# A four-layer graph network: last row panel kept in the ring between two passes, and rows of the column panels projected and normalized by pairs

## What was changed

Three things change. The row panel 7 that HOP1 reads last is not given back: its eight half-pair loads stay in the ring and serve all four PULL items of row 7, and its turned square (7, 7) stays in its turn tile for HOP2. HOP2 goes over the rows in another order, 7 and 4 first, three squares of row 4 ahead of (7, 7), and the turn tiles that are idle between the hops take loads. The rows of column panels are projected and normalized by pairs of panels (four times 1024 rows instead of eight times 512). With that, the `+ z` of layer 1 is added by a product of z with the identity, in place of VectorE raising the diagonal of the loaded squares.

```diff
-ROW_ORDER = {HOP1: range(PANELS), HOP2: (0, 7, 1, 6, 2, 5, 3, 4), CHEB1: range(PANELS - 1, -1, -1),
+ROW_ORDER = {HOP1: range(PANELS), HOP2: (7, 4, 0, 5, 1, 6, 2, 3), CHEB1: range(PANELS - 1, -1, -1),
...
+    if stage == HOP2 and i == 4:
+        return list(range(i, PANELS))
...
-HOP2_LIST = squares(HOP2)
+HOP2_LIST = squares(HOP2)[1:PANELS - 4] + squares(HOP2)[:1] + squares(HOP2)[PANELS - 4:]
+LAST_ROWS_AT = 1
...
-PULL_AFTER = {0: 7, 7: 7, 1: 6, 6: 7, 2: 6, 5: 7, 3: 6}
+PULL_AFTER = {7: 4, 4: 7, 0: 7, 5: 7, 1: 6, 6: 7, 2: 7}
...
-EARLY_SUMS = {0: 7, 1: 6}
+EARLY_SUMS = {7: 4, 1: 6}
...
-    return [(PULL, i, c) for c in range(QUARTERS - 1, i // 2 - 1, -1)]
+    return [(PULL, i, c) for c in range(QUARTERS - 1, (i // 2 if i < PANELS - 1 else 0) - 1, -1)]
...
-    return [(COLUMN, c, r) for r in range(PANELS - 1, 2 * c + 1, -1)]
+    return [(COLUMN, c, r) for r in range(PANELS - 2, 2 * c + 1, -1)]
...
-Y2_ORDER = (6, 5, 4, 3, 2, 1, 0, 7)
+Y2_ORDER = (3, 2, 1, 0)
+SAME = (PANELS - 1, PANELS - 1)
...
     if stage == PULL:
-        return halves(PULL, i, c)
+        return halves(HOP1 if i == PANELS - 1 else PULL, i, c)
+    if item == (HOP2,) + SAME:
+        return []
...
     for square in LOAD_LIST:
         slots = range(SLOTS if square[0] >= COLUMN else RING)
         s = min(slots, key=lambda s: gone[s])
+        if square[0] == HOP2:
+            t = min(between, key=lambda t: between[t][0])
+            if between[t][0] < gone[s] and LOAD_LAST[square][0] < TURN_AT[next_turn[t]]:
+                loads[RING + t] += 1
+                slot[square], count[square], after[square] = RING + t, loads[RING + t], between[t][1]
+                between[t] = LOAD_LAST[square][0], square
+                held[next_turn[t]] = square
+                continue
...
+            def own_rows(i, bank):
+                for b in range(PB):
+                    pe.matmul(bank[side(i), b * P:(b + 1) * P], z[:, i * PB + b, :], ident[:, :], start=False, stop=False)
...
-            pull_column(column_pulls(1)[:-1])
-            pull_row(ROW_ORDER[HOP2][-1])
-            pull_column(column_pulls(1)[-1:])
-            pulled_rows(6)
-            pull_column(column_pulls(0)[:1])
-            pulled_rows(5)
-            pull_column(column_pulls(0)[1:3])
-            pulled_rows(4)
-            pull_column(column_pulls(0)[3:5])
+            hop2_rows(ROW_ORDER[HOP2][-1])
+            for j in late_pulls():
+                pull_row(j)
+            pull_column(column_pulls(1))
+            pull_row(ROW_ORDER[HOP2][-1])
+            pull_column(column_pulls(0)[:2])
             pulled_rows(3)
-            pull_column(column_pulls(0)[5:])
+            pull_column(column_pulls(0)[2:3])
+            pulled_rows(2)
             below_rows(6)
+            pull_column(column_pulls(0)[3:])
+            pulled_rows(1)
             below_rows(5)
-            pulled_rows(2)
             below_rows(4)
+            pulled_rows(0)
             swap(0)
-            pulled_rows(1)
             below_rows(3, (1, 2))
-            pulled_rows(0)
             below_rows(2, (3, 4, 5))
-            pulled_rows(7)
...
-            def norm_pulled(k):
-                dve.wait_ge(rows_filled, ROWS_NO["pulled", k] + 1)
-                need(dve, y2_ready, Y2_ORDER.index(k))
-                work = work_of(PB)
...
+            def norm_pulled(c):
+                dve.wait_ge(rows_filled, ROWS_NO["pulled", c] + 1)
+                need(dve, y2_ready, Y2_ORDER.index(c))
+                count = 2 * PB
+                blocks = slice(c * count, (c + 1) * count)
+                work = work_of(count, wide_spare)
...
+                link(dve.tensor_tensor(work, work, for_all(0, count), ALU.add))
+                link(dve.scalar_tensor_tensor(work, work, 0.0, y1[:, blocks, :], ALU.max, ALU.add))
+                norm(count, y2[:, blocks, :], wide_spare).then_inc(y2_ready, 1)
```

More of the change, by code:

```diff
@@ L160, in sequence @@
             seq += pulls(i)
+    seq += column_pulls(2)
     for i in late_pulls():
         seq += pulls(i)
-    seq += column_pulls(2) + column_pulls(1)[:-1] + pulls(ROW_ORDER[HOP2][-1]) + column_pulls(1)[-1:]
-    seq += column_pulls(0) + belows(6) + belows(5) + belows(4) + belows(3) + belows(2) + belows(1) + belows(0)
+    seq += column_pulls(1) + pulls(ROW_ORDER[HOP2][-1])
+    seq += column_pulls(0)[:3] + belows(6) + column_pulls(0)[3:] + belows(5) + belows(4)
+    seq += belows(3) + belows(2) + belows(1) + belows(0)
     return seq + squares(CHEB1) + squares(CHEB2) + CHEB3_LIST
@@ L224, in load_times @@
 def load_times():
-    first, last, before = {}, {}, -1
+    first, last, turn_at, before = {}, {}, {}, -1
     for place, item in enumerate(SEQUENCE):
@@ L230, in load_times @@
         if item in TURN_NO:
-            at = before - 0.5
+            at = turn_at[item] = before - 0.5
         if item not in PULL_NO:
@@ L237, in load_times @@
                 last[square] = at, item
-    return first, last
-LOAD_FIRST, LOAD_LAST = load_times()
+    return first, last, turn_at
+LOAD_FIRST, LOAD_LAST, TURN_AT = load_times()
 LOAD_LIST = sorted(LOAD_FIRST, key=lambda s: LOAD_FIRST[s])
@@ L249, in places @@
 def places():
-    slot, count, after = {}, {}, {}
+    slot, count, after, held = {}, {}, {}, {}
     holder = [None] * SLOTS
@@ L255, in places @@
     gone = [-2] * RING + [None] * TILES
+    between, next_turn = {}, {}
     for square in TURN_LIST:
-        holder[RING + tile_slot(square)] = ("tile", square)
-        gone[RING + tile_slot(square)] = SEQUENCE.index(square)
+        t = tile_slot(square)
+        holder[RING + t] = ("tile", square)
+        gone[RING + t] = SEQUENCE.index(square)
+        if square[0] == HOP1:
+            between[t] = gone[RING + t], ("tile", square)
+        else:
+            next_turn.setdefault(t, square)
+    t = tile_slot((HOP1,) + SAME)
+    held[next_turn[t]] = (HOP2,) + SAME
+    del between[t]
     for square in LOAD_LIST:
@@ L266, in places @@
         gone[s] = LOAD_LAST[square][0]
-    return slot, count, after
-SLOT, LOADS, AFTER = places()
+    return slot, count, after, held
+SLOT, LOADS, AFTER, HELD = places()
 def turn_banks():
@@ L306, in is_far @@
 def is_far(stage, i, k):
-    return is_fused(stage, i, k) or stage == CHEB3 and ROW_ORDER[CHEB3].index(i) % 2 == 1
+    return is_fused(stage, i, k) or stage == HOP2 and i == 4 or stage == CHEB3 and ROW_ORDER[CHEB3].index(i) % 2 == 1
 def sum_order():
@@ L346, in bank_order @@
     for p, (_, i, k) in enumerate(HOP2_LIST):
-        if p == 0:
+        if p == LAST_ROWS_AT:
             rows.append(("hop1", PANELS - 1))
@@ L352, in bank_order @@
     rows.append(("hop2", ROW_ORDER[HOP2][-1]))
-    rows += [("pulled", k) for k in Y2_ORDER]
+    rows += [("pulled", c) for c in Y2_ORDER]
     for i in ROW_ORDER[CHEB1]:
@@ L494, in build @@
         z_ready = sem("z_ready")
-        diagonal_raised = sem("diagonal_raised")
         pull_joined = sem("pull_joined")
@@ L575, in lying @@
                 return slot_of(SLOT[square])[:, m, :]
+            if stage == PULL and i == PANELS - 1:
+                stage = HOP1
             start = SLOT[PULL if stage == HOP2 else stage, i, k // 2, m // 2] * TILE + (2 * (m % 2) + k % 2) * PANEL
@@ L579, in tile_of @@
         def tile_of(square):
+            if square == (HOP2,) + SAME:
+                square = (HOP1,) + SAME
             return slot_of(RING + tile_slot(square) if square in TURN_NO else SLOT[square])
@@ L738, in _ @@
             pool.wait_ge(cuts_named, PANELS)
-            pool.wait_ge(y2_ready, PANELS)
+            pool.wait_ge(y2_ready, QUARTERS)
             for b in range(BLOCKS):
@@ L784, in await_tile @@
                 if square not in TURN_NO:
-                    have(square)
+                    for load in loads_of(square):
+                        have(load)
                 else:
@@ L841, in pull_row @@
                     n, bank = SENT_NO[item], bank_of(item)
-                    if item == pulls(i)[-1]:
-                        pe.wait_ge(diagonal_raised, ROW_ORDER[HOP2].index(i) + 1)
                     if n == 0:
@@ L853, in pull_row @@
                                             start=(m == 0), stop=(m == PB - 1))
+                        if m == 0 and item[2] == i // 2:
+                            own_rows(i, bank)
                     ins.then_inc(pulled, 1)
@@ L859, in pull_column @@
                     _, c, r = item
-                    if r == PANELS - 1:
+                    if r == PANELS - 2:
                         pe.wait_ge(evacuated, PB * len(TURN_LIST))
@@ L868, in pull_column @@
                             ins = pe.matmul(bank_of(item)[side(k), :], z[:, r * PB + m, :], lying((COLUMN, r, k), m),
-                                            start=(r == PANELS - 1 and m == 0), stop=(r == 2 * c + 2 and m == PB - 1))
+                                            start=(r == PANELS - 2 and m == 0), stop=(r == 2 * c + 2 and m == PB - 1))
                     ins.then_inc(pulled, 1)
```

(61 more changed lines are left out.)

## The computation

```python
for k in range(2):                       # layer 0: two hops
    x = tanh(concatenate([adj @ x, x], axis=1) @ W[k])

deg = adj.sum(axis=0) + 1.0              # layer 1: the transposed matrix
dinv = where(deg > 0, rsqrt(deg), 0.0)
z = dinv[:, None] * (x @ W)
out = relu(dinv[:, None] * (adj.T @ z + z) + b)

terms = [x, adj @ x]                     # layer 2: Chebyshev, three passes
terms.append(2.0 * (adj @ terms[-1]) - terms[-2])   # twice
out = einsum('kni,kio->no', stack(terms), weight)

# layer 3: attention over all rows (here settled by one leading neighbour)
# between the layers: x = layernorm(x + layer(x))
```

## Where the time went without the edit

| what | us |
|---|---|
| median of 3 runs (1033.14 to 1038.56) | 1038.04 |
| the profiled execution's own time | 1040.49 |
| its span in the profile | 1038.7 |
| TensorE busy (share of the span) | 915.3 (88%) |
| VectorE busy | 474.3 (46%) |
| ScalarE busy | 257.6 (25%) |
| GpSimd busy | 73.9 (7%) |
| mean traffic to and from HBM | 362 GB/s |

### One profiled run, no edit

The page is one execution under the profiler, slowest core; times in us unless marked ns, Lnnn a source line. Parts: engine busy times, 40 slices in busy tenths (PEclk is TensorE's granted clock), DMA queues, the critical chain, the costliest instruction groups (busy, mean ns, idle before and its releaser), DMA issues.

```text
span 1038.7 us, 11851 instructions
## 1 busy us (share of the span) xinstructions
PE 915.3 (88%) x4274; PEld 454.2 (44%) x4274; DVE 474.3 (46%) x1283; ACT 257.6 (25%) x701; POOL 73.9 (7%) x88
## 2 busy tenths in 40 slices
PE   5899999999999799988878899999999999999600
PEld 3566666666664433333223453444444444344300
DVE  6697666655641515253315663433114311255545
ACT  3476656556453312121000130100000000000000
POOL 4000000000000000000000001112102200000073
PEclk9899999999999999999999999999999999999855
DMA  9999999999999979999999998999988998997022
GB/s 294 398 414 419 420 419 421 421 425 421 422 425 419 360 291 414 418 415 417 409 409 413 420 410 345 421 422 409 352 322 328 370 357 318 359 422 282 17 37 45
DMA packets 83870, 376.68 MB, mean 363 GB/s; under 512 B 19360, under 2 KB 19424, under 8 KB 55904
## 3 DMA queue, kind: packets, MB, share of 16 engines
q1 hardware_dynamic: 70624, 298.86, 72.8%
q10 hardware_dynamic: 9216, 67.11, 15.4%
q0 software_dynamic: 3968, 9.90, 3.2%
HBM read 306.64 MB, written 69.21 MB: 362 GB/s over the span
## 4 chain that ended last, share of the span: by engine, by line
PE 72%; DMA 17%; DVE 4%; POOL 3%; issue 3%; SPq 1%; ACT 0%; POOLq 0%; DVEq 0%; ACTq 0%
PE pe_far L806 28%; PE pe_near L809 17%; DMA arena<-in_adj_dram 11%; PE pe_turn L779 10%; DMA arena<-turned_scratch 6%; PE pe_rows L892 4%; POOL vectors L752 3%; PE pe_more L779 3%; PE pe_far L809 2%; PE pe_turn L833 2%; PE pe_far L852 2%; PE pe_near L833 2%; PE pe_flip L885 1%; PE pe_more L852 1%; PE pe_rows L1063 1%
## 5 line engine op out<-in xcount | busy, mean ns | idle before, releaser
L806 PE MATMUL pe_far<-arena,vectors 128*128 128x512 f32 x672 | 295.7, 593 | 0.6 <-DVE vectors L1605 0.5
L809 PE MATMUL pe_near<-arena,vectors 128*64 128x512 f32 x880 | 210.3, 605 | 8.4 <-ACT half_sums L1172 5.0
L806 PEld LDWEIGHTS pe_far<-arena,vectors 128*128 128x128 f32 x672 | 124.4, 190 | 142.5 <-issue 141.4
L1345 DVE MAX8 top<-arena 128x8 f32<-128x512 f32 x256 | 158.3, 680 | 55.1 <-DMA arena<-in_adj_dram 53.6
L1147 ACT ACTIVATE arena<-pe_turn 128x512 f32<-128x512 f32 x240 | 137.3, 595 | 147.7 <-PE pe_turn L779 146.4
L779 PE MATMUL pe_turn<-ident,arena 128*128 128x128 f32 x960 | 127.0, 285 | 22.4 <-DMA arena<-in_adj_dram 12.2
L779 PEld LDWEIGHTS pe_turn<-ident,arena 128*128 128x128 f32 x960 | 111.8, 146 | 63.8 <-issue 48.5
L809 PEld LDWEIGHTS pe_near<-arena,vectors 128*64 128x64 f32 x880 | 55.6, 137 | 111.3 <-issue 82.0
L742 POOL DMA_INDIRECT pulled_sums<-in_adj_dram,cut_no_u x32 | 30.5, 952 | 795.9 <-DVE vectors L1337 606.1
L1592 DVE TENSOR_TENSOR sums<-pe_far,sums 64x512 f32<-64x512 f32 x14 | 9.6, 683 | 150.0 <-PE pe_far L806 150.0
L868 PE MATMUL pe_turn<-arena,vectors 128*64 128x512 f32 x192 | 43.8, 597 | 11.7 <-DMA arena<-in_adj_dram 11.7
(11 more groups left out here) (181 smaller groups left out, 676.5 us busy)
## 6 DMA issues: line engine op xcount, KB each, us to landing
arena<-turned_scratch SPq DMA_DIRECT2D x154, 1024.0 KB, 11.0
arena<-in_adj_dram SPq DMA_DIRECT2D x128, 1024.0 KB, 18.9
turned_scratch<-arena ACTq DMA_DIRECT2D x64, 1024.0 KB, 8.2
vectors<-in_x_dram SPq DMA_DIRECT2D x8, 128.0 KB, 13.0
feats_scratch<-below SPq DMA_DIRECT2D x8, 128.0 KB, 4.0
out_dram<-shared SPq DMA_DIRECT2D x4, 256.0 KB, 2.6
pulled_sums<-in_adj_dram,cut_no_u POOLq DMA_INDIRECT x32, 7.2
vectors<-feats_scratch,neighbour_u POOLq DMA_INDIRECT x32, 2.5
```

The lines of the kernel that those rows point to most:

```text
L806: ins = pe.matmul(bank[:, :], vectors[:, k * PB + b, slot:slot + 2, :].rearrange("p a f -> p (a f)"), tile, start=(first and b == 0), stop ...
L809: ins = pe.matmul(bank[side(b), :], vectors[:, k * PB + b, slot, :], tile, start=(first and b < 2), stop=(last and b >= 2))
L1345: ins = dve.max(top8[:, m, :], lying(square, m))
```

## On the chip

Change in run time: -1.2%.

| what | before | after |
|---|---|---|
| median, us | 1036.19 (1033.14 to 1038.56, 4 runs) | 1023.75 (1023.23 to 1024.88, 4 runs) |
| the profiled execution's own time, us | 1040.49 | 1024.88 |
| its span, us | 1038.7 | 1023.1 |
| HBM read, MB | 306.64 | 297.21 |
| TensorE / VectorE busy, us | 915.3 / 474.3 | 916.9 / 458.5 |

The ratio is 0.9882, 95% interval 0.9854 to 0.9909: 12.4 us faster. The products of the squares are the same work. Products with the identity add 64 matmul records, 8.3 us of TensorE's busy time, and the projections by pairs take away 32 records. 9.43 MB of reads are gone, which is nine loads of 1.05 MB.

The account below looks back on a forecast made before the run. The prediction took two resources, DMA engines full nearly throughout and TensorE, to bound about 313 to 643 us. Its terms, -23 - 3 + 10 + 4 = -12 us, gave 1026 us, range 1011 to 1040.

Parts of the forecast that it names:

- -23 us of transfers: From about 313 to 643 us: nine loads of 1 MB removed from a full queue, 2.5 us each, together 23 us.
- -3 us of norms: Norms near 600 us fall from eight to four; counted as only 3 us because transfers bound the same stretch.
- +10 us of lost run-ahead: Late in HOP1, row 7 holds eight of ten ring slots, so 4 loads for HOP2 cannot run ahead: 10 us.
- +4 us of a late pull: Pull 7 waits for its z, which arrives late: 4 us lost.
- The rate of 409 to 421 GB/s that priced a load: In the full DMA queue, one load of 1.05 MB takes 2.5 us.
- the hole in the traffic at 360 us: At 360 to 380 us, DMA share 0.53, ring full of row panel 0 awaiting its z; stays about as is.
- the way to the other side: Held row starves DMA 25 us around HOP2's start, besides the old hole; z 7 waits add 5 us: about 1042 us.
- 20 us of VectorE saved: Near 600 us, the four norms saved are worth 20 us of VectorE, but only 3 us was counted.
- a few identity products more: Matmul counts practically equal: 32 pull items before and after, a few identity products more, 16 narrow projections fewer.

## Afterwards

### Why the prediction was right

The forecast was 1026 us (1011 to 1040) from -23 us of transfers, -3 us of norms, +10 us of lost run-ahead and +4 us of a late pull. The measured time is 1023.75 us, 12.4 us below the 1036.19 us before; the forecast was 12 us below 1038.04.

**Main cause: nine loads of 1 MB fewer in a stretch bound by transfers, less what the held row keeps the queue from loading.** HBM reads fall from 306.64 to 297.21 MB, 9.43 MB or 22.7 us at 415 GB/s. Three kernels bear it out. With six of these loads left out of the kernel before (its products read a resident buffer), and nothing held for them, it took 1018.45 us against 1034.68: 16.2 us for 15.2 us of transfers. With row 7 loaded again for its pulls (eight loads back, every product and norm as changed) the kernel took 1030.88 us, 7.1 us more than 1023.75 and 3.8 us below the kernel before on its chip. And with the loads into idle turn tiles forbidden it took 1028.45 us, 5.2 us more than the changed kernel's 1023.3 us on the same chip, for 1.9 to 2.4 MB (4.6 to 5.8 us) moved less at the start of HOP2. So about 8 of the 12 us come from the held row, as 20.2 us of loads saved less 12 to 14 us of loads held back, and the other 3.8 us from all the rest.

**The rate.** The rate of 409 to 421 GB/s that priced a load holds after the change: 424 at 360 to 380 us, 410 at 500 to 550. The Trainium skill says of one core streaming alone that it reaches about 425 GB/s, bounded by its 16 DMA engines (HBM Reference, "Specifications (TRN2)"). The trace agrees, with at most 424 in these windows.

**The price of holding: somewhat too small, and in another place.** The forecast took off 4 loads of run-ahead (10 us) and said that the hole in the traffic at 360 us stays. Measured over 300 to 400 us, the changed kernel moves 354 and 359 GB/s in its two profiles. With row 7 loaded again and the order of the work as changed it moves 412: 5.3 to 5.8 MB more, 13 to 14 us. Two kernels with the old order of the work (six loads left out, or paired norms alone) move 397 and 403: 3.8 to 4.9 MB more, 9 to 12 us. So the term is right within a few us, and mis-sized by 3 to 4 us against the closest kernel. But the old hole is gone, and the new one stands at 300 to 340 (274 GB/s), because the slots come free at pull 7. The forecast had named such a starved queue around the start of HOP2 only as the way to the other side. The depth of the old hole (206 GB/s at 360 to 380) belongs to the one profiled execution, in which TensorE stopped for 5 us and the granted clock was lower after it. The two kernels with the old order had 355 and 360 GB/s there.

**The late z of panel 7 cost nothing to speak of.** Row 7 is now the first to be pulled, and the forecast gave the wait for its z 4 us. TensorE's wait for it is 0.6 us; the squares (0, 2) and (0, 1) stand between the projection and the pull and cover the norm. This term was mis-sized by 3 us.

**The paired norms: the right order of size.** The forecast gave 3 us. Alone on the kernel before they brought 0.25% (0.15 to 0.34%), 2.6 us. In the changed kernel, taking them back cost 0.5 to 1 us by the medians (1024.25 against 1023.75 and 1023.3) and 1.4 to 2.7 us by the ratios to the kernel before on each chip, which is not resolved. The stretch is bound by transfers: its window of 500 to 550 us has a DMA share of 1.03 both before and after. And a paired norm takes 7.2 us from its second operation to its last (541.73 to 548.97), where a single one takes 5.3, so what waits behind one waits longer: TensorE waits 7.7 us in two waits for a join, the longer of them straight behind a paired norm. The granted clock is 0.83 in the 20 us around the longer of them, so TensorE runs part of that at 1.2 GHz. How much of the pairs' worth these waits take is not shown. The forecast's 20 us of VectorE saved were too many, because it took four whole norms off and a paired norm is longer than a single one: the pairs alone lower VectorE's busy time by 11.9 us (474.3 to 462.4), and the whole change by 15.8 us, the raised diagonals among it.

**The sum.** -22.7 for transfers, +9 to +14 for what is held back, +0.6 for z and 0 to -3 for the pairs give -8 to -16 us; -12.4 and, on another chip, -11.9 were measured. That the total came to within half a microsecond is partly luck: the late z cost 3 us less than forecast, and what was held back cost up to 4 us more.

**What was not separated.** The new order of HOP2 and the identity products in place of the raised diagonal have no run of their own. Together with the one load saved at the square (7, 7) and the paired norms they make the kernel with row 7 loaded again 0.36% (0.26 to 0.45%) faster than the kernel before; the paired norms alone make 0.25% (0.15 to 0.34%). At 2.5 us for the load and 2.6 us for the pairs 5.1 us would be expected where 3.8 us were measured, so the rest is worth nothing or costs about 1 us, which these runs do not resolve. The forecast counted "a few identity products more" at nothing. In the traces they add 8.3 us of TensorE's busy time, and TensorE's waits for the raised diagonal, 8.7 us in the kernel before, are gone; that the two cancel is an estimate from these numbers, which no run tests.

### What to carry to other kernels

Where the DMA queue is full and TensorE has gaps, price a change by the bytes it takes out of the queue and subtract the bytes that the held buffers keep it from moving: both at the measured rate. In this kernel a hole in the traffic early in such a stretch cost about its missing bytes, although TensorE hardly waited at that place (38.66 of 40 us busy at 274 GB/s); look at the GB/s of the windows, not only at the waits. Compare such windows with those of a kernel that differs in one thing, and not with a single profile of the kernel before. Lend buffers that are idle for a moment (here the turn tiles) to the loads: three such loads were worth 5 us.

### What was not expected of the hardware

One profiled execution can hold an event that the kernel does not usually have: here a stop of TensorE for 5 us with nothing that it waited for, the granted clock at 0.84 in 360 to 380 us and a hole of 206 GB/s, where two other kernels with the same code in that stretch move 355 and 360 GB/s, each in one profile. The time of that execution, 1040.49 us, 4.3 us above the kernel's median, was the hint; of the 15.6 us between the two spans, 12.4 are the change by the medians.
